# An attention step in two equal halves, with the values a step later

### What is the reference?

```python
x = x + 0.5 * ffn(layernorm(x))      # h = silu(x W1') * (x W3'); h W2', hidden size 1376
x = x + attention(layernorm(x))      # 32 heads of 16, rotary, causal
x = x + 0.5 * ffn(layernorm(x))
...
scores = jnp.einsum('bqhd,bkhd->bhqk', xq, xk) * scale
scores = jnp.where(causal[None, None], scores, NEG_INF)
probs = jax.nn.softmax(scores, axis=-1)
out = jnp.einsum('bhqk,bkhd->bqhd', probs, xv) @ wo.T
```

### What was edited?

A step's order on TensorE becomes, twice: a pair of scores of the next step, one part of the columns of the values of the step before, one part of the events. The parts are 256 + 256, 256 + 128 or 128 + 128 columns; a step of 128 columns has one. As the values come a step later, three buffers of probabilities are needed; the third is `y[1]`, whose reload with the residual moves to the end of attention. The copy of the output, its store and the load of the next values move one step later too.

```diff
--- before.py
+++ after.py
@@ -454,7 +454,7 @@
     for c in range(4):
         add(AT["y", PASS["f1", c], 2, CT - 1] + 1, "x1", c)
     for c in range(2):
-        add(AT["norm", PASS["q", c + 2], CT - 1] + 1, "res", c)
+        add(AT["norm", PASS["q", 2], CT - 1] + 1 if c == 0 else AT["step", STEPS - 1] + 2, "res", c)
         add(AT["y", PASS["f2", c], 2, CT - 1] + 2, "res", c + 2)
     for c in range(4):
         for t in range(CT):
@@ -480,7 +480,7 @@
         for half in range(2):
             add(AT["event", TURN[q][half]] + 1, "max", q, half)
     for b in range(B):
-        add(AT["step", (b + 1) * BQ * NS - 1] + 2, "sums", b)
+        add(AT["step", (b + 1) * BQ * NS - 1] + 4, "sums", b)
         add(AT["invert", (b, PIECES - 1)] + 1, "inverse", b)
         for c in (2 * b, 2 * b + 1):
             for piece in range(2):
@@ -563,6 +563,7 @@
                 ks.append(xl[0][:, :, :].rearrange("p (a b) t -> p a (b t)", a=2))
                 vq = [sb(f"vq{i}", [P, QT, 4, ONES], F32, heads) for i in range(2)]
                 pr = [sb(f"probs{i}", [P, 4, HALF], F32, heads) for i in range(2)]
+                pr.append(y[1][:, :, :])
                 osb = [sb(f"osb{i}", [P, HALF], F32, heads) for i in range(2)]
         banks = ctx.enter_context(nc.psum_tensor("fb", [P, BANKS, CHUNK], F32))
         fb = [banks[:, i, :] for i in range(BANKS)]
@@ -801,7 +802,9 @@
                             if c < 2:
                                 sp.wait_ge(norm_ok, NUMBER["norm", PASS["q", c + 2], CT - 1] + 1)
                                 sp.wait_ge(y_out[c % 2], y_stores("f1", c + 2))
-                            else:
+                            if c == 1:
+                                sp.wait_ge(pv_ok, STEPS)
+                            if c >= 2:
                                 sp.wait_ge(y_out[c % 2], y_stores("f2", c - 2))
                             sp.dma_start(y[c % 2][:, :, :], rows(x1_far, c)).then_inc(y_in[c % 2], 16)
                         elif what == "out":
@@ -1010,9 +1013,9 @@
                         pool.wait_ge(ones_ok, 2 * RINGQ)
                     if kind == "step":
                         q, j = what // NS, what % NS
-                        if j == HQ:
+                        if j == HQ + 1:
                             store_o(q, 0)
-                        if j == 0 and q > 0:
+                        if j == 1 and q > 0:
                             store_o(q - 1, 1)
                             if q + 1 < QUADS:
                                 load_v(q + 1)
@@ -1330,7 +1333,10 @@
                 def exps(g, pair):
                     _, half, j, q0, width = step(g)
                     act.wait_ge(st_ok, 2 * g + pair + 1)
-                    nc.scalar.activation(pr[g % 2][:, 2 * pair:2 * pair + 2, 0:width], pst[pair][:, :, 0:width],
+                    if g == 2 and pair == 0:
+                        act.wait_ge(y_out[1], y_stores("f1", 3))
+                        act.wait_ge(norm_ok, NUMBER["norm", PASS["q", 3], CT - 1] + 1)
+                    nc.scalar.activation(pr[g % 3][:, 2 * pair:2 * pair + 2, 0:width], pst[pair][:, :, 0:width],
                                          ACT.Exp, scale=SCALE).then_inc(ex_ok, 1)
 
                 def output(q, half):
@@ -1364,8 +1370,10 @@
                     if kind == "step" and what + 1 < STEPS:
                         exps(what + 1, 1)
                     flush(2 if kind == "first" else 1)
-                    if kind == "step" and what % NS in (HQ - 1, NS - 1):
-                        output(what // NS, 0 if what % NS == HQ - 1 else 1)
+                    if kind == "step" and what > 0 and what % NS in (0, HQ):
+                        output((what - 1) // NS, 0 if what % NS == HQ else 1)
+                    if kind == "step" and what == STEPS - 1:
+                        output(QUADS - 1, 1)
 
             @block.tensor
             def _(pe):
@@ -1573,18 +1581,23 @@
                                 last = add_mask(pst[pair][:, x:x + 1, 0:P], 1, x, part, part == 1)
                     last.then_inc(st_ok, 1)
 
-                def values(g):
+                def values(g, piece=None):
                     q, half, j, q0, width = step(g)
+                    middle = (width // P + 1) // 2 * P
+                    lo, hi = {None: (0, width), 0: (0, middle), 1: (middle, width)}[piece]
+                    if lo == hi:
+                        return
                     pe.wait_ge(ex_ok, 2 * g + 2)
                     if j == 0:
                         pe.wait_ge(o_ok, 2 * q + half + 1)
                         pe.wait_ge(v_in[q % 2], 16 * (q // 2 + 1))
                     for h in range(4):
-                        last = nc.tensor.matmul(po[32 * h:32 * h + ONES, q0 - half * HALF:HALF],
-                                                vq[q % 2][:, j, h, :], pr[g % 2][:, h, 0:width],
-                                                start=j == 0, stop=j == HQ * (half + 1) - 1,
+                        last = nc.tensor.matmul(po[32 * h:32 * h + ONES, HALF - width + lo:HALF - width + hi],
+                                                vq[q % 2][:, j, h, :], pr[g % 3][:, h, lo:hi],
+                                                start=j == 0 and lo == 0, stop=j == HQ * (half + 1) - 1,
                                                 tile_position=(0, 32 * h))
-                    last.then_inc(pv_ok, 1)
+                    if hi == width:
+                        last.then_inc(pv_ok, 1)
 
                 pe.wait_ge(ident_ok, 1)
                 masked = False
@@ -1601,14 +1614,15 @@
                         scores(0, 0)
                         scores(0, 1)
                     elif kind == "step":
-                        if what + 1 < STEPS:
-                            for pair in range(2):
-                                scores(what + 1, pair)
-                        for u in OF_STEP[what][0]:
-                            event(u)
-                        values(what)
-                        for u in OF_STEP[what][1]:
-                            event(u)
+                        for piece in range(2):
+                            if what + 1 < STEPS:
+                                scores(what + 1, piece)
+                            if what > 0:
+                                values(what - 1, piece)
+                            for u in OF_STEP[what][piece]:
+                                event(u)
+                        if what == STEPS - 1:
+                            values(what)
                     for i in items:
                         if ITEMS[i][0] in PE_KINDS:
                             unit(ITEMS[i])
```

### What did one profiled run look like?

The page is one execution under the profiler, slowest core; times in us unless marked ns, Lnnn a source line. Parts: engine busy times, 40 slices in busy tenths (PEclk is TensorE's granted clock), DMA queues, the critical chain, the costliest instruction groups (busy, mean ns, idle before and its releaser), DMA issues.

```text
span 1508.6 us, 23289 instructions
## 1 busy us (share of the span) xinstructions
PE 1431.5 (95%) x9220; PEld 1005.4 (67%) x9220; DVE 814.6 (54%) x1424; ACT 510.1 (34%) x769; POOL 415.7 (28%) x490
## 2 busy tenths in 40 slices
PE   4799999999999999899999999999999999899999
PEld 3677778778787767454454454444587888688887
DVE  6664444542433385688888898886154232434222
ACT  4442220121111110566666666665521111111111
POOL 3431112753212242633232222330311121111111
PEclk9999999999999999899999999997999999999999
DMA  8247876787566575634334354322046566454753
GB/s 283 112 167 279 310 280 232 262 298 253 181 206 240 187 262 188 196 94 97 69 87 99 79 134 102 83 63 72 25 168 226 199 260 241 165 223 167 256 192 138
DMA packets 78107, 270.66 MB, mean 179 GB/s; under 512 B 14576, under 2 KB 26544, under 8 KB 56496
## 3 DMA queue, kind: packets, MB, share of 16 engines
q1 hardware_dynamic: 58800, 226.95, 43.3%
q0 software_dynamic: 9984, 25.44, 6.7%
q10 hardware_dynamic: 9216, 16.78, 3.3%
HBM read 204.11 MB, written 64.49 MB: 178 GB/s over the span
## 4 chain that ended last, share of the span: by engine, by line
PE 82%; ACT 5%; DVE 4%; issue 3%; DMA 3%; POOL 2%; ACTq 1%; SPq 1%; DVEq 0%; POOLq 0%
PE fb L1387 53%; PE po L1583 9%; PE psc L1542 6%; ACT probs L1333 3%; PE fb L1567 3%; PE pst L1567 3%; PE fb L1542 2%; DMA slot<-slots_scratch 2%; PE fb L1508 1%; PE fb L1432 1%; ACTq L1310 1%; PE psc L1508 1%; DVE max_half L1176 1%; POOL gs L956 1%; PE pst L1508 1%
## 5 line engine op out<-in xcount | busy, mean ns | idle before, releaser
L1387 PE MATMUL fb<-xh,slot 128*128 128x512 f32 (+1 forms) x1664 | 533.3, 395 | 10.6 <-DMA slot<-slots_scratch 3.6
L1387 PEld LDWEIGHTS fb<-xh,slot 128*128 128x128 f32 (+1 forms) x1664 | 310.6, 187 | 84.7 <-issue 5.1
L1387 PE MATMUL fb<-xl,slot 128*128 128x512 f32 (+1 forms) x832 | 325.5, 391 | 0.0
L945 POOL TENSOR_TENSOR gs<-gb,gs 128x512 fp32r<-128x512 f32 (+1 forms) x88 | 113.6, 1291 | 540.7 <-ACT gs L1290 540.6
L1387 PE MATMUL fb<-slot,gs 128*128 128x512 f32 (+1 forms) x1020 | 242.4, 394 | 2.1 <-DMA slot<-slots_scratch 2.0
L1387 PEld LDWEIGHTS fb<-slot,gs 128*128 128x128 f32 (+1 forms) x1020 | 190.1, 189 | 47.1 <-issue 7.0
L1176 DVE TENSOR_REDUCE max_half<-psc 128x1 f32<-128x512 f32 (+3 forms) x313 | 197.9, 656 | 39.1 <-PE psc L1542 18.0
L1333 ACT ACTIVATE probs<-pst 128x1024 f32<-128x1024 f32 x192 | 156.3, 814 | 162.2 <-PE pst L1508 117.3
L1265 ACT ACTIVATE th<-fb 128x512 f32<-128x512 f32 (+1 forms) x88 | 52.5, 596 | 452.1 <-PE fb L1387 447.0
L1387 PEld LDWEIGHTS fb<-xl,slot 128*128 128x128 f32 (+1 forms) x832 | 155.5, 187 | 33.1
L1095 DVE SCALAR_TENSOR_TENSOR ub<-th,fb 128x512 f32<-128x512 f32 (+1 forms) x88 | 60.5, 687 | 213.0 <-ACT th L1265 213.0
(11 more groups left out here) (109 smaller groups left out, 1694.9 us busy)
## 6 DMA issues: line engine op xcount, KB each, us to landing
slot<-slots_scratch SPq DMA_DIRECT2D x141, 1024.0 KB, 5.0
slots_scratch<-slot SPq DMA_DIRECT2D x17, 1024.0 KB, 3.9
slots_scratch<-stage SPq DMA_DIRECT2D x8, 1024.0 KB, 6.7
o_scratch<-osb POOLq DMA_DIRECT2D x32, 256.0 KB, 3.8
ks<-kh_scratch SPq DMA_DIRECT2D x44, 128.0 KB, 5.4
qs<-qh_scratch POOLq DMA_DIRECT2D x88, 64.0 KB, 2.5
v_scratch<-va SPq DMA_DIRECT2D x16, 272.0 KB, 2.5
vq<-v_scratch POOLq DMA_DIRECT2D x16, 272.0 KB, 7.4
```

Of the source, the lines that this page charges most:

```text
L945: nc.gpsimd.tensor_tensor(g[0:n, 1, :], gb[k % 2][0:n, :], g[0:n, 0, :].bitcast(F32), ALU.subtract).then_inc(gl_ok, 1)
L1387: last = nc.tensor.matmul(bank, w, x, start=i == 0, stop=i == len(pairs) - 1)
```

### How long did it take before?

| what | value |
|---|---|
| time, median of 3 runs (range) | 1506.37 us (1502.67 to 1506.95) |
| the profiled execution: its time, its span | 1510.37 us, 1508.6 us |
| busy share of the span: TensorE matmul, VectorE, ScalarE, GpSimd | 95%, 54%, 34%, 28% |
| exponentials (L1333, both buffers) | 192 + 192, 156.3 us + 155.6 us |
| values (L1583, all widths) | 1536 matmul records, 168.5 us |
| TensorE's mean granted clock over the span | 0.981 of full speed |

### What did the forecast say?

TensorE, its busy mark hiding waits, set the pace, with VectorE the next limit some 12% below. Waits, fills and copy, -29 + 16 + 5, gave about -8 us, or -9 with attention's tail: 1497 us, range 1474 to 1519.

### Faster or slower?

The edit cost 5.6% of the run time.

| | before | after |
|---|---|---|
| median (range) | 1506.66 us (1502.67 to 1511.8, 4 runs) | 1596.14 us (1584.04 to 1643.56, 4 runs) |
| ratio after / before, 95% interval | | 1.0565 (1.0491 to 1.0639) |
| profiled execution: its time, its span | 1510.37 us, 1508.6 us | 1598.88 us, 1597.1 us |
| granted clock, mean over the span | 0.981 | 0.926 |

The kernel became 5.65% slower. The ratio leaves out runs that lie over 1.5% above the fastest of their kernel, here the one of 1643.56 us.

A forecast was written before the change was run, and what follows sets the result against it.

The forecast's parts named there:

- The waits, "29 us": In attention, TensorE's loads wait 15.8 us per 250 for VectorE and ScalarE; all going would save 29 us over roughly 455.
- The fill of a second block of values, 16 us: In attention steps, splitting the values adds 0.2 us, half overlapped: 0.1 us in 10 of 12 steps of 16 quads.
- The copy of the output, 0.15 us 32 times, 5 us: At each half's end, the 0.604 us output copy stands closer before the next half's first values, which wait 0.15 us.
- The way to the other side: In attention, fills not overlapping (32 us), full copy stalls (19 us), waits gone: near 1528 us; half overlap 1515; slower 0.30.
- The reload of the residual and the stores: The quad's store and the residual load moved to the end of attention should hide; no time was added for them.

### Why was the prediction wrong?

The prediction was 1497 us (1474 to 1519); the kernel took 1596.14 us.

**The main cause of the slowdown is TensorE's clock.** In the changed kernel attention runs 211 us at 1.2 GHz, before 40 us. A quad of heads takes 48.62 us there and 29.93 us at 2.4 GHz, so the stays at half clock cost about 81 us instead of 15: by this estimate 66 of the 88.5 us by which the profiled execution grew. Most of the other 21 us are a slower quad at full clock, 29.93 instead of 28.61 us.

What keeps the clock low is the new order, in which the two pairs of scores are parted by values and events. With such an order alone, nothing delayed and the copy of the output where it was, the kernel took 1854.82 us: the clock fell at the start of attention, as it also does before, and came back only 809 us later. The same halved values in the old order took 1510.82 us. With the delay in the old order the time was 1530.48 us and no stay at half clock in attention was longer than 30.7 us; with the same delay and whole values in the changed order the stays were up to 109.2 us. All 12 runs of the three kernels with a changed order and the copy at its place behind the exponentials had a mean clock of 0.952 or less, and every run in the old order whose clock is on record 0.957 or more. With the copy moved ahead of the second exponential the changed order ran at 0.926 to 0.985, so it does not hold the clock down in every execution.

What in the order keeps the clock down is not settled. It is no idle time that the profile marks: with the order alone TensorE is marked busy 98.23 to 98.55 of 100 us at a clock of 0.50, and before it is marked 97.56 at 1.00. The Trainium skill, page "TensorE: Matmul & The Clock Gate", section "What's actually happening", says that a monitor halves the clock or gives it back by how busy TensorE has been of late. The two levels agree with these traces; by the profile's busy mark the level cannot be told, as those two windows show.

Point by point:

- **The waits, "29 us".** The prediction took the time for which weight loads wait for VectorE and ScalarE, 15.8 us in 250, as time to be won, and let all of it go. This step of the sum failed, and with it the sign. A part of the waits only moved: in 160 us at full clock the loads waited 10.6 us for ScalarE ahead of the scores before, and 9.9 us ahead of the values after. The part that did go did not quicken the pace. With the copy of the output moved ahead of the second exponential, the loads waited 14.9 us for the two engines in that stretch, against 26.7 before, and TensorE was marked busy 157.97 of 160 us, against 155.65; yet a quad took 29.09 us, not less than 28.61. A load's wait was thus no time that TensorE could win one for one. Before, its matmuls themselves were marked idle for ScalarE only 3.8 us in that stretch, though a matmul's mark can hide waiting. Waits and fills together were forecast to take 13 us off and, the copy's wait left out, put 8 us on (0.48 us a quad); how these 8 us divide is open.
- **The fill of a second block of values, 16 us.** With the two parts side by side too large: the split alone made a quad 0.06 us longer at full clock, 1 us in all, and the kernel 1.0029 times as long, 4 us, at a mean clock that was 0.004 lower. In the change the parts stand apart, with other work between; no run prices that by itself.
- **The copy of the output, 0.15 us 32 times, 5 us.** The mechanism was right and the size too small. At the border of the two halves of a quad the first values waited 0.84 us for it, at the end of a quad 0.39. Moving the copy between the two exponentials took 0.84 us off each quad, 0.42 a border and 13 us in all.
- **The clock** had no term at all. The row the sum started from said 1.00, and the sum was made as if that were given. It was not: the trace of before had the clock at 0.95 and 0.85 at the two ends of attention. The wait for the copy then added falls in the middle. The clock fell right at that wait at 866.5 us in the changed kernel; with the copy moved, no fall was left between 700 and 1000 us in the profiled run. Not every such wait brings a fall: the one at 806.6 us did not.
- **The way to the other side** in the prediction, fills that do not overlap and a copy that stalls in full, ended at 1528 us. (With half of the fills overlapped, the same terms give 1512 us, not the 1515 that stands there.) The runs of the changed kernel, drawn out to a clock of 0.984, give an estimate of 1531 us. That the two are close is luck: 1528 has 32 us of fills, 19 of copy and 29 of waits gone, while of the 24 us measured the copy is 13, the rest of the pace 8, and some 3 are not accounted for. The other 65 us, up to 1596, were outside what was considered.
- **The reload of the residual and the stores** hide, as forecast: from the last copy of the output to the end both kernels take 428.5 us.

Open remain why the changed kernel does get its clock back, after 78.5 and 109.2 us, while the order alone does not, since the two also differ in the delay and in the place of the first events; and whether the halves of the values or the parting of the two score pairs is the harm. With whole values in the changed order, still a step late, the stays were 78.5 and 109.2 us as well, so the split is not needed for them. Each kernel has one trace, so how far its stays vary from run to run is known from the mean clocks alone.

### What carries over to other kernels?

Read the granted clock of a stretch before costing an order of TensorE's work, at its start and end above all: where it has dipped and come back, a new order can change how long it stays low (here from 10.2 to 78.5 us at one dip, and to 809 with the order alone), and that can be worth more than every wait in the sum. Do not price the wait of a weight load as time of TensorE: here 11.8 us of such waits fewer in 160 us went with a quad 0.48 us longer. Compare progress by work that does not change (a reduction's busy time, the spacing of a copy), not by TensorE's busy share, which read 98% at half clock. When a result is consumed a step later, follow its buffer round: here the copy that frees the accumulator slid behind two exponentials, and moving it between them took out 0.84 us per quad in one order and merely moved the wait in the other.

### What was not expected of the hardware?

An order of matmuls held TensorE at half clock for 809.0 us while the profile marked it busy over 98% of the time. The same block of values, 256 columns for four heads, took 0.63 us at 806.65 us and 1.06 us at 866.52 us. And where the clock fell in the middle of attention, the weight load there had waited only 0.83 to 1.09 us for ScalarE, and 0.35 us or less for VectorE in the kernel with the delay alone.
